# Graph attention: one maximum for groups that share a tile, and a running total in two fixed buffers

### Which function is being tuned?

```python
h = (x @ W.T).reshape(n, H, D)                      # n = 3125, H = 8, D = 32
h_src, h_dst = h[src], h[dst]                       # 50,000 edges
alpha = einsum('ehd,hd->eh', h_src, a_src) + einsum('ehd,hd->eh', h_dst, a_dst)
enc = relu(edge_attr @ edge_W.T + edge_b).reshape(-1, H, D)
alpha = alpha + sum(enc * h_dst, axis=-1)
alpha = where(alpha >= 0, alpha, 0.2 * alpha)
amax = segment_max(alpha, dst)
ex = exp(alpha - amax[dst])
denom = segment_sum(ex, dst)
attn = ex / maximum(denom[dst], 1e-10)
out = segment_sum(h_src * attn[..., None], dst)
```

### Which lines change?

The window of each group is compared with the others of its batch once, ahead of the loop (`same_windows`). A batch then takes the maxima of all its groups in one addition of a penalty (0 for the same tile, -2^100 for another) and one reduction; column 0 of `tops` carries the last maximum into the next batch. All groups of a tile in a batch share that maximum, so only the first group of a batch scales the old total by `fall`; the others multiply it by a per-group 0 or 1 (`keep`) and add the matmul's result in one operation. The total alternates between two buffers, and ScalarE copies it to the tile's slice of `acc` after every group, under an index that ScalarE now loads instead of VectorE. `acc` is cleared in the stage before. Buffers `rb`, `dif` and `gtop` are dropped, and their results are written in place.

```diff
...
-def nodes1(nc, a, cst, A, wts, s_wts, x, n_table, ytable, wt, hparts, hdram):
+def nodes1(nc, a, cst, A, wts, s_wts, x, n_table, ytable, wt, hparts, hdram, acc):
...
             V.memset(none[:], 0.0).then_inc(s_none, 1)
+            link(V.memset(acc[:], 0.0))
             dve.wait_ge(s_av, 32)
...
-    top = a.sb("top", [P, NT, H], BF16)
+    apart = a.sb("apart", [P, NB, BG, BG + 1], BF16)
+    tops, spread = a.sb("tops", [P, BG + 1, H], BF16), a.sb("spread", [P, BG, H, BG + 1])
...
-    fall = [a.sb(f"fall{s}", [P, BG, H]) for s in two]
+    fall = [a.sb(f"fall{s}", [P, H]) for s in two]
+    total = [a.sb(f"total{s}", [P, HW]) for s in two]
...
             def falls(t):
-                w = len(groups(t))
                 act.wait_ge(s_new, t + 1)
-                S.activation(fall[t % 2][:, 0:w], fall[t % 2][:, 0:w], ACT.Exp).then_inc(s_fall, 1)
+                S.activation(fall[t % 2][:], fall[t % 2][:], ACT.Exp).then_inc(s_fall, 1)
+
+            def keep_total(g):
+                b = act.value_load(gb[0:1, g:g + 1], min_val=0, max_val=NT - 1)
+                act.wait_ge(s_add, g + 1)
+                if g:
+                    act.wait_ge(s_kept, g)
+                S.copy(acc[:, bass.ds(b, 1), :].rearrange("p a c -> p (a c)"), total[g % 2][:]).then_inc(s_kept, 1)
...
+                if 0 <= s - LAG - 2 < NG:
+                    keep_total(s - LAG - 2)
+            act.wait_ge(s_kept, NG)
...
-            def bucket_of(g):
-                return dve.value_load(gb[0:1, g:g + 1], min_val=0, max_val=NT - 1)
+            def same_windows():
+                ids = msg[1][:].rearrange("p q c -> p (q c)")
+                known = ids[:, 1:NB * BG + 1].rearrange("p (t j) -> p t j", j=BG)
+                past = ids[:, 0:NB * BG].rearrange("p (t j) -> p t j", j=BG)
+                link(V.memset(ids[:, 0:NB * BG + 1], 1.0))
+                link(V.tensor_copy(ids[:, 1:NG + 1], keep[:]))
+                link(V.tensor_tensor(keep[:], ids[:, 1:NG + 1], ids[:, 0:NG], ALU.is_equal))
+                link(V.tensor_tensor(apart[:, :, :, 0], known, past[:, :, 0:1].broadcast_to([P, NB, BG]), ALU.is_equal))
+                link(V.tensor_tensor(apart[:, :, :, 1:BG + 1], bc(known, 2, BG), bc(known, 3, BG), ALU.is_equal))
+                link(V.tensor_scalar(apart[:], apart[:], -1.0, BIG, ALU.add, ALU.mult))
...
-            def maxima(t, buckets):
+            def maxima(t):
                 gs = groups(t)
-                w = len(gs) * G
+                n, w = len(gs), len(gs) * G
                 dve.wait_ge(s_top, t + 1)
                 link(V.tensor_tensor(cand[:, 0:w], a_top[:, 0:w * H].rearrange("p (c h) -> p c h", h=H),
                                      bc(penn[:, t * BC:t * BC + w], 2, H), ALU.add))
-                link(V.tensor_reduce(gtop[:, 0:len(gs)], cand[:, 0:w].rearrange("p (g q) h -> p g h q", q=G), AX, ALU.max))
-                for j, b in enumerate(buckets):
-                    old, new = top[:, bass.ds(b, 1), :].rearrange("p a h -> p (a h)"), ntop[t % 2][:, j, :]
-                    link(V.tensor_tensor(new, old, gtop[:, j, :], ALU.max))
-                    link(V.tensor_tensor(fall[t % 2][:, j, :], old, new, ALU.subtract))
-                    link(V.tensor_copy(old, new))
-                dve.sem_inc(s_new, 1)
+                link(V.tensor_reduce(tops[:, 1:n + 1, :], cand[:, 0:w].rearrange("p (g q) h -> p g h q", q=G), AX, ALU.max))
+                link(V.tensor_tensor(spread[:, 0:n, :, 0:n + 1], bc(tops[:, 0:n + 1, :].rearrange("p i h -> p h i"), 1, n),
+                                     bc(apart[:, t, 0:n, 0:n + 1], 2, H), ALU.add))
+                link(V.tensor_reduce(ntop[t % 2][:, 0:n, :], spread[:, 0:n, :, 0:n + 1], AX, ALU.max))
+                link(V.tensor_tensor(fall[t % 2][:], spread[:, 0, :, 0], ntop[t % 2][:, 0, :], ALU.subtract))
+                V.tensor_copy(tops[:, 0, :], ntop[t % 2][:, n - 1, :]).then_inc(s_new, 1)
+                dve.wait_ge(s_new, t + 1)
...
-            def gathered(g, b):
+            def gathered(g):
                 t, j = g // BG, g % BG
-                to = acc[:, bass.ds(b, 1), :].rearrange("p a (h d) -> p (a h) d", d=D + 1)
-                dve.wait_ge(s_fall, t + 1)
-                link(V.tensor_tensor(to, to, bc(fall[t % 2][:, j, :], 2, D + 1), ALU.mult))
-                dve.wait_ge(s_acc, g + 1)
-                V.tensor_tensor(to, to, p_acc[g % 2][:, 0:HW].rearrange("p (h d) -> p h d", d=D + 1), ALU.add).then_inc(s_add, 1)
+                last, to = total[(g + 1) % 2], total[g % 2]
+                if g >= 2:
+                    dve.wait_ge(s_kept, g - 1)
+                if j == 0:
+                    dve.wait_ge(s_fall, t + 1)
+                    link(V.tensor_tensor(to[:].rearrange("p (h d) -> p h d", d=D + 1),
+                                         last[:].rearrange("p (h d) -> p h d", d=D + 1), bc(fall[t % 2][:], 2, D + 1), ALU.mult))
+                    dve.wait_ge(s_acc, g + 1)
+                    V.tensor_tensor(to[:], to[:], p_acc[g % 2][:, 0:HW], ALU.add).then_inc(s_add, 1)
+                else:
+                    dve.wait_ge(s_acc, g + 1)
+                    V.scalar_tensor_tensor(to[:], last[:], keep[:, g:g + 1], p_acc[g % 2][:, 0:HW], ALU.mult,
+                                           ALU.add).then_inc(s_add, 1)
                 dve.wait_ge(s_add, g + 1)
 
-            link(V.memset(acc[:], 0.0))
-            link(V.memset(top[:], -BIG))
-            held = {}
+            same_windows()
+            link(V.memset(tops[:, 0, :], -BIG))
+            link(V.memset(total[1][:], 0.0))
...
```

More of the change, by code:

```diff
@@ L1869, in split, with attention @@
     link(V.tensor_copy(parts[2], rest))
-def attention(nc, a, cst, etab, segtab, ewz, ix1, penn, gb, hparts, hdram, acc):
+def attention(nc, a, cst, etab, segtab, ewz, ix1, penn, gb, keep, hparts, hdram, acc):
     RS, SE = 12, 10
@@ L1888, in attention @@
     al = [a.sb(f"al{s}", [P, BC, H]) for s in two]
-    run, rb, back = a.sb("run", [P, P]), a.sb("rb", [P, P]), a.sb("back", [P, P], BF16)
-    cand, gtop = a.sb("cand", [P, BC, H]), a.sb("gtop", [P, BG, H])
+    run, back = a.sb("run", [P, P]), a.sb("back", [P, P], BF16)
+    cand = a.sb("cand", [P, BC, H])
     ntop = [a.sb(f"ntop{s}", [P, BG, H], BF16) for s in two]
-    fall = [a.sb(f"fall{s}", [P, BG, H]) for s in two]
-    dif, ex = a.sb("dif", [P, BC, H]), [a.sb(f"ex{s}", [P, BC, H]) for s in two]
+    fall = [a.sb(f"fall{s}", [P, H]) for s in two]
+    total = [a.sb(f"total{s}", [P, HW]) for s in two]
+    ex = [a.sb(f"ex{s}", [P, BC, H]) for s in two]
     msg = [a.sb(f"msg{s}", [P, G, HW]) for s in two]
@@ L1901, in attention @@
     (s_z, s_enc, s_h, s_prod, s_red, s_adst, s_al, s_line, s_chain, s_rb, s_back, s_backc, s_top, s_new, s_fall, s_edge,
-     s_dif, s_ex, s_msg, s_wide, s_acc, s_add, s_go, s_weight) = (a.sem(m) for m in (
+     s_dif, s_ex, s_msg, s_wide, s_acc, s_add, s_go, s_weight, s_kept) = (a.sem(m) for m in (
          "z", "enc", "h", "prod", "red", "adst", "al", "line", "chain", "rb", "back", "backc", "top", "new", "fall", "edge",
-         "dif", "ex", "msg", "wide", "acc", "add", "go", "weight"))
+         "dif", "ex", "msg", "wide", "acc", "add", "go", "weight", "kept"))
     s_rows, s_hz, s_seg = ([a.sem(f"{m}{s}") for s in range(k)] for m, k in (("rows", RS), ("hz", SE), ("seg", 2)))
@@ L1985, in tops @@
                 pe.wait_ge(s_rb, t + 1)
-                T.transpose(p_back[:, 0:w], rb[0:w, :], cst["ident"][0:w, 0:w]).then_inc(s_back, 1)
+                T.transpose(p_back[:, 0:w], run[0:w, :], cst["ident"][0:w, 0:w]).then_inc(s_back, 1)
                 pe.wait_ge(s_backc, t + 1)
@@ L2070, in exponents @@
                 act.wait_ge(s_dif, t + 1)
-                S.activation(ex[t % 2][:, 0:w], dif[:, 0:w], ACT.Exp).then_inc(s_ex, 1)
+                S.activation(ex[t % 2][:, 0:w], al[t % 2][:, 0:w], ACT.Exp).then_inc(s_ex, 1)
             encodings(0)
@@ L2122, in segments @@
                 link(V.tensor_tensor_scan(run[0:w], seg[t % 2][0:w, 0, :], p_line[0:w, 0:P], 0.0, ALU.add, ALU.max))
-                V.tensor_tensor(rb[0:w], run[0:w], seg[t % 2][0:w, 1, :], ALU.mult).then_inc(s_rb, 1)
-            def maxima(t, buckets):
+                V.tensor_tensor(run[0:w], run[0:w], seg[t % 2][0:w, 1, :], ALU.mult).then_inc(s_rb, 1)
+            def maxima(t):
                 gs = groups(t)
-                w = len(gs) * G
+                n, w = len(gs), len(gs) * G
                 dve.wait_ge(s_top, t + 1)
@@ L2141, in differences @@
                 dve.wait_ge(s_edge, t + 1)
-                V.tensor_tensor(dif[:, 0:w], al[t % 2][:, 0:w], a_edge[:, 0:w * H].rearrange("p (c h) -> p c h", h=H),
+                V.tensor_tensor(al[t % 2][:, 0:w], al[t % 2][:, 0:w], a_edge[:, 0:w * H].rearrange("p (c h) -> p c h", h=H),
                                 ALU.subtract).then_inc(s_dif, 1)
@@ L2169, in _ @@
                     products(s)
-                if s < NG:
```

(9 more changed lines are left out.)

### Where does the old version spend its time?

One profiled execution on the slowest core, in us unless ns is written; L12 is line 12 of the kernel. 1 busy time (PEld: TensorE's weight loads), 2 busy tenths in 40 slices (PEclk: granted clock), 3 DMA queues, 4 the chain that ended last, 5 costly groups with the idle time before them and its releaser, 6 DMA issues. The chain is left out here.

```text
span 2803.8 us, 41621 instructions
## 1 busy us (share of the span) xinstructions
PE 1979.2 (71%) x12552; PEld 1511.7 (54%) x12552; DVE 1746.1 (62%) x3598; ACT 782.7 (28%) x2040; POOL 1298.3 (46%) x1222
## 2 busy tenths in 40 slices
PE   0166666666559985799812678888888876978995
PEld 0044444454347764699801356666666653327994
DVE  6755555545457778555467689999998987112222
ACT  5333233233200001233313323333333223323331
POOL 2077777777720000355402577777777730002221
PEclk9987777777779997799955799889998988998998
DMA  3155555655458843322232455555555764001113
GB/s 74 32 189 189 182 177 181 188 179 173 163 197 295 292 168 114 117 71 72 61 98 78 122 145 146 147 148 146 149 146 146 132 89 173 23 2 33 37 37 110
DMA packets 238828, 366.01 MB, mean 131 GB/s; under 512 B 94406, under 2 KB 149338, under 8 KB 238231
## 3 DMA queue, kind: packets, MB, share of 16 engines
q1 hardware_dynamic: 182178, 206.91, 24.1%
q0 software_dynamic: 56160, 156.43, 19.8%
q10 hardware_dynamic: 274, 0.00, 0.0%
HBM read 232.23 MB, written 130.94 MB: 130 GB/s over the span
## 5 line engine op out<-in xcount | busy, mean ns | idle before, releaser
L1939 POOL DMA_INDIRECT att_rows<-hdram,top_ix x488 | 549.2, 1125 | 152.2 <-issue 149.1
L764 POOL DMA_INDIRECT mtab<-msgs_rw,msgs_ix x488 | 488.4, 1001 | 251.6 <-issue 135.4
L653 PE MATMUL msgs_p_m<-nodes_n,msgs_hott 128*128 x976 | 328.7, 495 | 40.9 <-issue 33.5
L588 DVE TENSOR_TENSOR msgs_rw<-msgs_p_m,msgs_sorted 128x1024 f32<-128x1024 f32 x122 | 149.4, 1225 | 285.1 <-PE msgs_p_m L653 231.2
L2011 PE MATMUL att_p_acc<-att_msg,att_hot 128*128 128x264 f32 x976 | 286.2, 444 | 35.6 <-DVE att_msg L2150 25.6
L653 PEld LDWEIGHTS msgs_p_m<-nodes_n,msgs_hott 128*128 128x128 f32 x976 | 229.8, 247 | 95.9 <-issue 55.9
L834 PE MATMUL sums_part<-sums_rows,sums_hot 128*128 128x256 f32 x976 | 224.2, 389 | 36.9 <-DVE sums_hot L809 36.6
L1156 POOL IOTA route_column<- 128x50 f32 (+1 forms) x2 | 0.3, 171 | 539.3 <-POOLq L1095 303.7
L2011 PEld LDWEIGHTS att_p_acc<-att_msg,att_hot 128*128 128x128 f32 x976 | 197.5, 212 | 85.5 <-DVE att_msg L2150 29.8
L1356 PE MATMUL exp_y<-exp_own,exp_ht 128*128 128x256 f32 x1032 | 239.0, 379 | 2.4 <-issue 2.4
L2041 ACT ACTIVATE att_enc<-att_p_z 128x1024 f32<-128x1024 f32 x122 | 124.9, 1023 | 404.3 <-PE att_p_z L1952 404.3
(11 more groups left out here) (363 smaller groups left out, 3396.2 us busy)
## 6 DMA issues: line engine op xcount, KB each, us to landing
sums_rows<-mtab SPq DMA_DIRECT2D x122, 520.0 KB, 4.6
etab<-msgs_et SPq DMA_DIRECT2D x122, 288.0 KB, 2.3
att_hz<-etab SPq DMA_DIRECT2D x122, 288.0 KB, 3.0
first_w<-in_L_ffn_w SPq DMA_DIRECT2D x16, 512.0 KB, 4.6
ffn0x_w<-in_L_ffn_w SPq DMA_DIRECT2D x16, 512.0 KB
ffn_w<-in_L_ffn_Wd SPq DMA_DIRECT2D x8, 1024.0 KB, 10.7
mtab<-msgs_rw,msgs_ix POOLq DMA_INDIRECT x488, 2.7
att_rows<-hdram,top_ix POOLq DMA_INDIRECT x488
```

Source lines behind the costliest of these rows:

```text
L588: V.tensor_tensor(rw[g % RS][:, :, 0:C], p_m[g % 2][:], bc(rows[:, g, :, 6], 2, C), ALU.mult).then_inc(s_rw, 1)
L653: last = T.matmul(p_m[g % 2][:, q, :], hott[g % 2][:, q, :], node, start=True, stop=True)
L764: nc.gpsimd.indirect_dma_start(mtab, bass.IndirectOffsetOnAxis(ap=ix[:, g, q:q + 1], axis=0), rw[g % RS][:, q, :], None).then_inc(s_free[g ...
L1939: nc.gpsimd.indirect_dma_start(rows[:, g % RS, q, :], None, hdram, bass.IndirectOffsetOnAxis(ap=ix1[:, g, q:q + 1], axis=0)).then_inc(s_ro ...
```

### How long did it take before?

| what | before |
|---|---|
| median of 3 runs | 2808.18 us (2805.1 to 2809.53) |
| the profiled execution | 2805.54 us, span 2803.8 us, mean granted clock 0.863 |
| first att_enc product to last sum on VectorE | 1582.7 to 2331.0 us |
| busy over the whole span | PE 71%, VectorE 62%, GpSimd 46%, ScalarE 28% |
| busy in 1800 to 2000 us (200 us) | PE 164.78, VectorE 181.48, GpSimd 158.26, ScalarE 61.41 us |

### What was predicted before the run?

VectorE paces the attention stage, but after the change GpSimd's unchanged gathers bound it: 31 us lead, less some 3 us landing, plus about 2 us tail, less half a microsecond for ScalarE's last copy, gives 30 us: 2778 us, range 2750 to 2794.

### What happened to the run time?

New time over old: 0.9789, so faster.

The changed kernel takes 2748.82 us (median of 8 runs, 2741.28 to 2754.22) against 2808.15 us before: ratio 0.9789, 95% interval 0.9777 to 0.9801, about 59 us. The forecast was 2778 us with a range down to 2750, so the gain is about twice the one forecast. The profiled execution has a span of 2747.8 us, 56.0 us less.

What follows compares the result with a forecast made beforehand.

Steps and rivals of the forecast that it cites:

- The gathers themselves are not shortened: GpSimd's 488 gathers, attention stage: stay at 549.2 us; most 0.95 us, those meeting the message multiply some 1.9 us.
- GpSimd would become the limit: Attention stage after the change: VectorE waits for GpSimd's gathers, 5.75 us a group against 5.9 us for VectorE's group.
- the 93 us forecast: VectorE, attention stage: small operations 88 us replaced by 34 us, running-total multiply 39 us less; alone it would reach 2715 us.
- The lead of 31 us: Stage end: last gather ends 31 us before VectorE reads the last rows; gained, less some 3 us for landing.
- The tail after the last read: After VectorE reads the last rows, 23.4 us: about 2 us saved, less half a microsecond for ScalarE's last copy.
- Clearing the total in the earlier stage: Clearing the total, 5.6 us, moves to where VectorE mostly waits for loads.
- ScalarE's copy: Slower case: copy and register load fall between VectorE's additions, 0.4 us in 122 groups, 49 us, 2827 us; slower 0.03.

### Why was the prediction wrong?

**The main cause of the gain.** After the change the gathers on GpSimd pace the attention stage, and they themselves got shorter: 488 gathers took 500.6 us instead of 549.2 us, 48.6 of the 56.0 us by which the span shrank. A gather that starts while VectorE runs the message multiply is held until that multiply ends. VectorE's steps, shortened by the multiply and the small operations that the change removes, put the messages elsewhere against the gathers' cadence of 1.25 us: about as many gathers are caught (105 before, 110 after), but with 0.50 instead of 0.90 us of the message still to run. That it is the place, and not the amount of VectorE's work, was shown by adding work back to the changed kernel. One copy out of PSUM in three groups of four lengthened the gathers to 533.7 us and the kernel to 2778.63 us; the same copy made twice shortened them to 478.7 us, while the kernel took 2786.25 us, since VectorE then paced it. Nor did the removed multiply hold GpSimd up by itself to any amount that counts: in the kernel before, the gathers that start in it lose 0.7 us in all.

**"The gathers themselves are not shortened" was the step that failed.** The prediction saw that the long gathers are those that meet the message multiply, and took their length as fixed, at some 1.9 us, because the multiply stays. The trace of the kernel before had the sign against it: its held gathers take anything from 1.04 to 1.98 us. How long a gather is held depends on when in the multiply it starts, and that depends on the lengths of the steps, which the change alters. The interval between two messages shows it. In the kernel before, two messages lay 4.65 us apart in one step of four. The gather held by the first ends 0.82 us after it and the next ones start 1.12, 2.37 and 3.62 us after it; the second message runs from about 3.4 us on, so the third gather is caught 0.2 us into it, and is held 0.86 us. In the changed kernel these messages lie 4.25 us apart, so the same gather starts 0.6 us into the message, and is held 0.45 us. That the new lengths made the holds shorter, and not longer, is the outcome of these intervals, which the prediction did not work out; the one copy made them longer again.

The Trainium skill, "SBUF — State Buffer", section "Who interferes with whom", says that a VectorE instruction with two SBUF inputs contends with a GpSimd instruction that reads SBUF, and that issue order decides which of the two blocks. The trace agrees on both sides: a gather begun inside the message ends 0.82 us after the message's end; the ten of the changed kernel that start within 0.04 us of its start keep their 0.95 us, and those messages take 1.24 to 1.30 us instead of 1.22. The same section infers that a `tensor_tensor` doesn't stall transfers issued from GpSimd; these gathers are issued there and are held by one, and here the measurement decides. Which access of the gather is the held one, no run here shows.

**That GpSimd would become the limit was right.** VectorE's work fell by some 85 of the 93 us forecast (51 in the small operations, 34 in the running total), more than the gain. The wait for gathered rows rose from 4.8 to 52.7 us. With one copy put in, which made VectorE's work 39 us longer, that wait hardly changed (47.2 us), since the gathers still paced the stage.

**The lead of 31 us was mostly not to be had.** The prediction let VectorE read the last rows 3 us after the last gather instead of 31.4; it was 25.0 us. VectorE waited 9.2 of these for rows, 8.5 for the batch before the last and 0.7 for the last, and worked through the steps between the two reads in most of the rest. At the end of the stage transfers land late. The views of the transfers in two stretches of the changed kernel, 1900 to 1980 us and 2180 to 2240 us (queue: packets, MB, share of 16 engines; issues: count, median us to landing):

```profile
q0 software_dynamic: 2841, 7.98, 42.4%
...
att_rows<-hdram,top_ix POOLq DMA_INDIRECT x60, 3.4
...
q0 software_dynamic: 1617, 4.55, 81.1%
...
att_rows<-hdram,top_ix POOLq DMA_INDIRECT x38, 23.1
```

Rows land in 3.4 us in the middle and 23.1 us at the end, and a byte takes about 2.5 times as long there (60 us x 0.811 / 4.55 MB against 80 us x 0.424 / 7.98 MB). The kernel before has the same jam, with VectorE still behind it (2230 to 2330 us: 4.78 MB for 47.4% of 100 us, against 7.43 MB for 36.7% of 80 us at 1900 to 1980 us, again 2.5 times as long for a byte). The term was taken from the loads' median on the profile's page, which says nothing about the end. By this term alone the gain would have been about 6 us, not 28. The two errors point opposite ways and the shorter gathers were the larger, which is why the forecast was only a factor of two off.

**The smaller terms.** The tail after the last read shrank by 2.5 us (1.5 forecast). Clearing the total in the earlier stage left no cost that can be told from the differences in the stage's start: the first product of the four kernels that do so starts between 1581.8 and 1585.2 us, against 1582.7. The multiply-add took 482 ns where the addition had taken 429, 5 us in all. ScalarE's copy, 411 ns a group, never showed as a wait of VectorE.

**TensorE is not the cause.** Its mean granted clock in the middle of the stage (1700 to 2100 us) rose from 0.89 and 0.91 before to 0.96 and 0.97 after. But with one copy added back, or with only the shared maximum kept and the running total scaled and added for every group as before (2772.35 us), it is 0.94 to 0.96, with gathers some 30 us longer; the time goes with the gathers there. VectorE's waits for the destination rows from TensorE, 15.7 us in the changed kernel, are shorter in these two slower ones (10.0 and 12.8 us).

### What carries over to other kernels?

When a change frees one engine and another becomes the limit, ask whether the second engine's operations keep their length: if they are long only when they meet something on the first engine, they will meet it at another place. Compare the starts of the two sides, not only their counts and mean durations, and test with a filler of one and of two lengths that touches no shared operand; if the second filler undoes what the first did, it is the place and not the load. A lead read off the last pair of rows is no slack until the landing time at that very end has been looked up.

### What was not expected of the hardware?

More work on VectorE made GpSimd faster: gathers of 533.7 us with 39 us of copies, 478.7 us with twice as many. The hold is sharp, 0.82 us from the message's end to the gather's with a spread of 0.01 us over 105 gathers, and in the five traces only operations of VectorE with two inputs in SBUF hold a gather. A gather that comes first by a hair delays the message in turn, but by no more than 0.08 us.

The last gathers' rows take some seven times as long to land as those in the middle (23.1 against 3.4 us). Counted from the edges' destinations, tile by tile in groups of 512, 110 of the 122 groups hold edges, and the last 12 are padding whose columns all point at one zero row. That the repeated reads of one row slow the transfers there is likely, but wasn't tried.
